# Reordering the attention tail and the router load of a linear-attention and mixture-of-experts kernel

## The edit

Seven moves in program order; no operation is added or taken out. The load of `in_router` is issued behind unit 1 of the weights instead of unit 3. On GpSimd and ScalarE the second tile's fourth quad comes ahead of the split of unit 1. On TensorE the denominators come ahead of the first numerator, and the second numerator ahead of the first projection. On VectorE the clamp of the denominators comes one masked score earlier, both quotients come ahead of the statistics, and both normalisations ahead of the copies of the transposed tokens. On ScalarE the second standard deviation comes ahead of the split of unit 4 and the first rounding.

```diff
--- before.py
+++ after.py
@@ -282,7 +282,7 @@
                 if u >= RAW_SLOTS:
                     sp.wait_ge(s_d, u + 1 - RAW_SLOTS)
                 sp.dma_start(raw[:, u % RAW_SLOTS, :], w_units[u]).then_inc(s_raw[u], 16)
-                if u == 3:
+                if u == 1:
                     sp.dma_start(in_router[:, :], router_in).then_inc(s_in_router, 16)
             sp.wait_ge(s_yo, 1)
             sp.dma_start(out[:, 0, :], yo[:, 0, :]).then_inc(s_out, 16)
@@ -324,8 +324,8 @@
             upper_weights(0)
             split_weights(0)
             causal_part(0)
+            causal_part(1)
             split_weights(1)
-            causal_part(1)
             for u in range(2, UNITS):
                 split_weights(u)
                 for v in POOL_LOWER_AFTER.get(u, ()):
@@ -390,8 +390,8 @@
 
             scores_copy(0)
             table(1, ACT.Sqrt)
+            scores_copy(1)
             split(1)
-            scores_copy(1)
             act.wait_ge(s_rdt, 1)
             S.activation(rdt[:, :].rearrange("p (g l) -> p g l", g=QUADS), rdtb, ACT.Copy).then_inc(s_rdtc, 1)
 
@@ -407,10 +407,10 @@
             split(2)
             split(3)
             deviation(0, 0)
+            S.activation(identr[:, :], ident, ACT.Copy).then_inc(s_idr, 1)
+            deviation(0, 1)
             split(4)
             tokens_upper(0)
-            S.activation(identr[:, :], ident, ACT.Copy).then_inc(s_idr, 1)
-            deviation(0, 1)
             split(5)
             tokens_upper(1)
             table(2, ACT.Silu)
@@ -551,26 +551,26 @@
             dve.wait_ge(s_cum, 1)
             V.scalar_tensor_tensor(prod[:, :], cum, zs[:, 0:1], fq[:, :], ALU.add, ALU.mult).then_inc(s_prod, 1)
             masked_scores(1, 0)
-            masked_scores(1, 1)
             dve.wait_ge(s_dent, 1)
             V.tensor_scalar(dmax[:, :], dent, 1e-6, None, ALU.max).then_inc(s_dmax, 1)
+            masked_scores(1, 1)
             dve.wait_ge(s_dmax, 1)
             V.reciprocal(rden[:, :], dmax[:, :]).then_inc(s_rden, 1)
             masked_scores(1, 2)
             divide(0)
+            divide(1)
             dve.wait_ge(s_y, 1)
             stats(0, 0, yb[0])
             moments(0, 0)
-            divide(1)
-            deviation(0, 0)
-            normalise(0, 0, yb[0], x1s[:, 0, :], s_x1)
             dve.wait_ge(s_y, 2)
             stats(0, 1, yb[1])
             moments(0, 1)
+            deviation(0, 0)
+            normalise(0, 0, yb[0], x1s[:, 0, :], s_x1)
+            deviation(0, 1)
+            normalise(0, 1, yb[1], x1s[:, 1, :], s_x1)
             tokens(0)
             tokens_lower(0)
-            deviation(0, 1)
-            normalise(0, 1, yb[1], x1s[:, 1, :], s_x1)
             tokens(1)
             tokens_lower(1)
             biased()
@@ -753,13 +753,13 @@
                                   att[:, t, g, P * h:P * h + P], start=False, stop=True, skip_group_check=True)
                 last.then_inc(s_numt, 1)
 
-            pe.wait_ge(s_sm, 1)
-            attended(0)
             pe.wait_ge(s_prod, 1)
             for g in range(QUADS):
                 last = mm(dent[QW * g:QW * g + QW, :], same_head_of, prod[:, DW * g:DW * g + DW], start=True, stop=True,
                           skip_group_check=True)
             last.then_inc(s_dent, 1)
+            pe.wait_ge(s_sm, 1)
+            attended(0)
             pe.wait_ge(s_rden, 1)
             pe.wait_ge(s_att_act, TILES)
             for g in range(QUADS):
@@ -773,9 +773,9 @@
                 pe.wait_ge(s_in_router, 16)
                 mm(yb[t], aot[:, t, :], wo, start=False, stop=True, skip_group_check=True).then_inc(s_y, 1)
 
+            attended(1)
             pe.wait_ge(s_rdtc, 1)
             output(0)
-            attended(1)
             output(1)
             keep_warm(2, bank[3])
```

## The computation

```python
def reference(...):                       # x: 4 x 512 x 128, float32
    x = _layernorm(x + _linear_attention(x, W_qkv, W_out))   # 16 heads of 8, chunked causal, elu + 1
    x = _layernorm(x + ffn(x))
...
    # attention: num = (q k^T * causal) v + q S ;  den = the same with ones for v
    out = num / jnp.maximum(den, 1e-06)[..., None]
    return out @ W_out.T
...
    # ffn: sigmoid router (top 4 of 8 groups, top 8 of 64 experts), 64 experts of width 88, shared one of 176
    routed = einsum('eth,te->th', vmap(_mlp)(Wg, Wu, Wd), rw)
    return routed + _mlp(x, Sg, Su, Sd)   # _mlp: silu(x Wg) * (x Wu) @ Wd
```

## Where the time went without the edit

| what | value |
|---|---|
| median of 3 runs | 85.69 us (85.27 to 86.9) |
| profiled execution, its own time | 85.42 us |
| its span (slowest core, core 2) | 83.6 us |
| spans of cores 0 to 7 | 83.1, 82.0, 83.6, 82.6, 83.5, 82.3, 80.9, 82.3 us |
| mean granted TensorE clock of cores 0 to 7 | 0.979, 0.979, 0.959, 0.979, 0.959, 0.979, 1.000, 0.977 |

### Profiler output for the unedited kernel

One profiled execution on the slowest core, in us unless ns is written; L12 is line 12 of the kernel. 1 busy time (PEld: TensorE's weight loads), 2 busy tenths in 40 slices (PEclk: granted clock), 3 DMA queues, 4 the chain that ended last, 5 costly groups with the idle time before them and its releaser, 6 DMA issues.

```text
span 83.6 us, 1898 instructions; the slowest of 8 cores (80.9 to 83.6 us)
## 1 busy us (share of the span) xinstructions
PE 72.4 (87%) x561; PEld 64.9 (78%) x561; DVE 52.1 (62%) x134; ACT 46.5 (56%) x92; POOL 40.9 (49%) x34
## 2 busy tenths in 40 slices
PE   2993998269928999999999999999999999999910
PEld 1481666158628999999999999999999999999800
DVE  0007587521552869866995537539888889599070
ACT  0749294343059568685522066677788766577220
POOL 5000280868232259888850027787778870606000
PEclk9999999995696599999999999999999999999999
DMA  0673989999998100000577969872000000000002
GB/s 4 186 187 112 288 149 292 299 289 336 291 291 324 51 0 0 8 0 0 188 184 159 235 140 316 206 188 90 0 0 0 12 0 4 0 0 0 0 0 63
DMA packets 4473, 10.22 MB, mean 122 GB/s; under 512 B 496, under 2 KB 1520, under 8 KB 4464
## 3 DMA queue, kind: packets, MB, share of 16 engines
q1 hardware_dynamic: 4320, 10.05, 42.9%
q10 hardware_dynamic: 144, 0.07, 0.3%
HBM read 9.98 MB, written 0.13 MB: 121 GB/s over the span
## 4 chain that ended last, share of the span: by engine, by line
PE 70%; DMA 16%; DVE 4%; SPq 3%; issue 2%; ACT 0%; DVEq 0%; ACTq 0%
PE psum L800 17%; PE psum L801 16%; PE psum L804 16%; PE psum L843 11%; DMA in_router<-router_in 11%; DMA in_const<-const_in 5%; PE psum L752 2%; SPq L284 2%; PE psum L851 2%; PE psum L774 1%; PE psum L771 1%; DVE yo L497 1%; DVE bns L485 1%; PE psum L689 1%; DVE rstd L493 1%
## 5 line engine op out<-in xcount | busy, mean ns | idle before, releaser
L315 POOL TENSOR_TENSOR wl<-raw,wh 128x512 fp32r<-128x512 f32 (+1 forms) x23 | 35.1, 1526 | 22.5 <-ACT wh L343 21.7
L800 PE MATMUL psum<-x1th,wh 128*128 128x256 f32 x92 | 28.4, 308 | 0.0
L801 PE MATMUL psum<-x1th,wl 128*128 128x256 f32 x92 | 26.6, 289 | 0.0
L804 PE MATMUL psum<-x1tl,wh 128*128 128x256 f32 x92 | 26.5, 288 | 0.0
L800 PEld LDWEIGHTS psum<-x1th,wh 128*128 128x128 f32 x92 | 18.2, 198 | 0.2
L801 PEld LDWEIGHTS psum<-x1th,wl 128*128 128x128 f32 x92 | 18.1, 197 | 0.2
L804 PEld LDWEIGHTS psum<-x1tl,wh 128*128 128x128 f32 x92 | 18.1, 197 | 0.0
L343 ACT ACTIVATE wh<-raw 128x512 fp32r<-128x512 f32 (+1 forms) x22 | 15.8, 723 | 1.2 <-DMA raw<-w_units 1.2
L424 ACT ACTIVATE qx<-psum 128x512 f32<-128x512 f32 x12 | 7.2, 599 | 9.0 <-PE psum L804 9.0
L843 PE MATMUL psum<-att,raw 128*128 128x256 f32 x44 | 11.0, 379 | 0.0
L424 ACT ACTIVATE gates<-psum 128x512 f32<-128x512 f32 x11 | 6.6, 599 | 7.6 <-PE psum L804 7.5
(11 more groups left out here) (128 smaller groups left out, 100.2 us busy)
## 6 DMA issues: line engine op xcount, KB each, us to landing
raw<-w_units SPq DMA_DIRECT2D x23, 384.0 KB, 8.0
in_pre<-pre_in SPq DMA_DIRECT2D x1, 208.5 KB, 4.3
in_a<-a_in SPq DMA_DIRECT2D x1, 192.0 KB, 2.5
in_b<-b_in SPq DMA_DIRECT2D x1, 130.5 KB, 2.5
in_xpre<-x_pre_in SPq DMA_DIRECT2D x1, 128.0 KB, 3.4
in_const<-const_in SPq DMA_DIRECT2D x1, 128.0 KB, 4.2
in_router<-router_in SPq DMA_DIRECT2D x1, 128.0 KB, 9.3
out<-yo SPq DMA_DIRECT2D x1, 64.0 KB, 1.5
```

The costliest lines, as they stand in the source:

```text
L315: G.tensor_tensor(wl[:, u % W_SLOTS, 0:width(u)], raw[:, u % RAW_SLOTS, 0:width(u)], wh[:, u % W_SLOTS, 0:width(u)].bitcast(f32), ALU.subt ...
L800: mm(dst, big, hi, start=start, stop=False, skip_group_check=True)
L801: mm(dst, small, hi, start=False, stop=False, skip_group_check=True)
L804: return mm(dst, big, lo, start=False, stop=stop, skip_group_check=True)
```

## On the chip

Change in run time: -4.6%.

The changed kernel takes 81.57 us (median), against 85.48 us for the kernel before on the same chip: a ratio of 0.954, 95% interval 0.947 to 0.961.

What follows compares the result with a forecast made beforehand. TensorE was taken as the bound, busy without a gap from the first gate product to 76.5 us. The serial chain ahead shortens by 2.9 us, of which 2.6 were counted, giving 83.1 us, range 81.7 to 84.5.

Steps and rivals of the forecast that it cites:

- the wait for in_router that goes: Output projection on the slowest core: its wait for in_router until 17.97 us disappears, as the load lands some 2.5 us sooner.
- the second numerator that keeps the full clock: TensorE, right behind the reciprocals' broadcast: the second numerator takes 1.1 us, where before its 1.89 us fell into a lowered clock.
- the round trip that the two normalisations share: Between projections and expert stage: both normalisations share one round trip to ScalarE; first gate product at about 22.8 us, 2.9 earlier.
- cores that are late for other reasons start it about 1.5 to 2 us earlier: Start of the expert stage (first gate product) on otherwise late cores: about 1.5 to 2 us earlier.
- moves only from 15.77 to about 15.4: Broadcast of the reciprocals: starts only slightly earlier, since the reciprocal still stands behind one more masked score.
- near 19.0: Output projection: both projections done near 19.0 us instead of 22.2.
- the first expert product 3.8 us behind that: First gate product at about 22.8 us, after projections done near 19.0; the upper rounding waits behind two weight splits.
- the 2.5 counted: Load of in_router: two 384 KB units fewer ahead of it, at about 300 GB/s, land it some 2.5 us sooner.
- on some core: First expert units: a clock dip expected again on some core, after a thin stretch while VectorE normalises.
- the 1.7 counted: First expert units: dip costs roughly 1.7 us; if most cores dip, time stays about 85.5 us (within 2%: 0.22).
- 2.9 us of chain down to 2.6: Slowest core: first gate product 2.9 us earlier, but only 2.6 us of gain counted, for a clock dip expected on some core.

## Looking back

### Why the prediction missed its range

The forecast was 83.1 us, 81.7 to 84.5; measured were 81.57 us, 0.13 us below the range. The direction and the place were right, and so were three mechanisms: the wait for in_router that goes, the second numerator that keeps the full clock, and the round trip that the two normalisations share. The sizes were too small, and one step failed.

The main cause of the gain: the serial chain of attention, projection and normalisation ahead of the expert stage got shorter, and the expert stage starts at 22.0 to 22.2 us on all eight cores instead of 24.4 to 27.0. From the slowest core of before to the slowest after that is 3.74 us: 0.8 ahead of the broadcast of the reciprocals, 2.7 from there to the second projection, and 0.25 behind it. What follows takes as long as before: from that start to the end of the span 57.9 us on the slowest core of before (83.6 less 25.74) and 57.9 on the slowest after (79.9 less 22.00); on the cores without a dip of the clock it is 56.5 to 56.6, before and after.

- The failed step: "cores that are late for other reasons start it about 1.5 to 2 us earlier". They start it 4.5 and 4.8 us earlier (core 0: 26.52 to 22.02; core 4: 26.99 to 22.22). By that step core 4 would have kept a span of 81.5 to 82.0 us (83.5 less 1.5 to 2) and held up the time of the whole chip; its span is 78.8. What made these two later than core 2, the slowest of before, was GpSimd's mask of one group of attention scores. It stood behind the split of weight unit 0, whose landing varies by core; the first numerator waits for the mask, and the denominators stood behind that numerator. So the reciprocals came at 16.05 and 16.16 us on cores 0 and 4, and at 14.78 on core 2. With the denominators in front, they start at 14.08 to 14.20 us on all cores, and the broadcast of cores 0 and 4 comes 1.9 and 1.65 us earlier. From there to the second projection these cores gain 2.8 and 3.25 us more, like core 2 with its 2.7; behind it they lose 0.1 to 0.2. The role of the mask and of the denominators is shown both ways: with GpSimd's mask alone moved ahead of unit 0 in the kernel before, the reciprocals came at 14.36 to 14.83 us on every core and the ratio to before was 0.974 (0.965 to 0.983); with the denominators put back in the changed kernel, the expert stage started 0.6 us later on a core with an early unit 0 and 2.05 us later on one with a late one. The trace of core 4 before has the mask in its place in GpSimd's order: the scores that it works on were copied by 11.49 us, and it began at 13.34, behind the split of unit 0. The Trainium skill says in "TensorE: Matmul & The Clock Gate", section "Architectural detail: the array is 16× 32×32, not 1× 128×128", that the queues of ScalarE and VectorE are strictly first in, first out, and GpSimd's too for each of its processors; this trace agrees.
- A mis-sized term: the broadcast of the reciprocals "moves only from 15.77 to about 15.4". It starts at 14.97 on the slowest core, and at 14.97 to 14.99 on five of eight. The reciprocal did stand behind one more masked score, but from the denominators at 12.81 through the clamp, that score and the reciprocal it takes 2.16 us to the broadcast, not the 2.6 that 15.4 implies.
- Two more terms were 0.2 us too large each: both projections done "near 19.0", 3.6 us behind the broadcast, and the first expert product 3.8 us behind that. The projections are done at 18.41 us, 3.4 behind the broadcast, and the product starts 3.6 behind that. The 1.1 us for the second numerator was right (1.08). With the second numerator put back behind the first projection, the way from the broadcast to the second projection was 4.34 us instead of 2.98, so the filled wait is worth 1.36 us. With the two normalisations put apart, the first expert product came 1.0 to 1.2 us later.
- In_router is no longer waited for, as forecast; before, three of eight cores waited 0.3 to 0.9 us for it, the slowest 0.65. It lands 4.7 us after its issue on the slowest core instead of 9.3. On core 2 it lands at 13.4 us instead of 17.8, 4.4 us sooner and not the 2.5 counted; the sum did not hang on that. This is read from the traces, and it was not undone by itself. "DMA: Bandwidth & Descriptors" in the Trainium skill, section "Queues, rings and completion order", says that the descriptors of one queue are taken in ring order on each engine; the shorter landing behind two units fewer agrees with it.
- The clock in the expert stage: a dip in the first expert units was foreseen "on some core" and came, on two cores in the profile (spans 79.9 and 79.8 us against 78.6), at 1.2 to 1.3 us each, not the 1.7 counted. The prediction took 2.9 us of chain down to 2.6 for it and the late cores. That was wrong: the slowest core of before had the same dip, so nothing was to be taken off.
- The clock in the second numerator: before, it fell on six of eight cores (1.88 to 1.94 us against 1.08). From broadcast to second projection it took 5.79 us on core 0, where it fell, and 4.28 on core 7, where it held; neither waited for in_router. With dummy products in TensorE's waits of the kernel before, the numerator took 1.08 us on all eight cores, that way took 4.33 us on core 5, and the ratio was 0.967 (0.952 to 0.981). After the change it is 2.98. So about 1.5 us of that way are the clock and 1.3 the order; on the slowest core of before it took 5.67 us, of which TensorE waited 0.65 for in_router. How much of the time is clock and how much order is not settled. Nor does the clock belong to one move: with only the denominators moved in the kernel before, the numerator kept 1.08 us on all eight cores, and with the denominators or the second numerator put back in the changed kernel, on seven of eight, in one profiled execution each.

The miss adds up: 0.8 us more in the chain than counted (0.4 ahead of the broadcast, 0.4 behind it), 0.3 us taken off in vain, and 0.2 us in the part of the time outside the span (85.42 less 83.6 before, 81.47 less 79.9 after) give the 1.3 us between the 2.6 forecast and the 3.9 measured. The other 0.2 us of the 1.5 between 83.1 and 81.57 is the kernel before itself, 85.69 us when the forecast was made and 85.48 beside the result.

### What to carry to other kernels

Where the time is that of the slowest of many cores, look at the late cores as well as the slowest one, and follow their lateness back to its source: here one weight transfer, through an in-order engine that did two unrelated jobs, reached a reciprocal several steps on. Put short work that starts a long dependent chain ahead of long work that can wait, and put the long work into the wait that follows. Moves that act on the same waits need not add up: the mask alone, the denominators alone and the dummy products alone each gave 2.6 to 3.3 per cent, on two chips, and the whole change 4.6. A cost that the slowest core already pays before the change is not to be taken off the gain.

### What the runs showed of the hardware

The granted clock fell in the kernel before although TensorE's longest wait ahead of it was 1.45 us on core 2. The windows of that core show it busy for 0.94 of 3.00 us, in 11 instructions, and the next stretch at 0.67 (the stretch and its length, then busy us and instructions of PE, PEld, DVE, ACT and POOL, then granted clock, DMA share and GB/s):

```profile
15.00:18.00 3.00, 0.94 (x11) 0.70 (x11) 1.17 (x3) 1.50 (x4) 2.21 (x3) 1.00 1.00 299
18.00:20.70 2.70, 2.70 (x39) 2.20 (x39) 0.48 (x2) 0.82 (x2) 2.40 (x3) 0.67 0.96 319
```

Cores 6 and 7 of before were busy for 1.08 of the same 3.00 us and kept the full clock. After the change that stretch is nearly full (2.91 us on core 5), and the thin one is 18.00 to 20.70. Core 5 after the change:

```profile
18.00:20.70 2.70, 1.30 (x8) 0.60 (x7) 1.96 (x9) 1.31 (x4) 1.62 (x2) 1.00 0.97 291
...
22.50:25.70 3.20, 3.20 (x17) 3.20 (x17) 1.84 (x20) 2.03 (x6) 1.49 (x2) 0.50 0.99 333
```

and core 6:

```profile
18.00:20.70 2.70, 1.29 (x8) 0.61 (x7) 1.96 (x9) 1.31 (x4) 1.75 (x2) 1.00 0.98 308
...
22.50:25.70 3.20, 3.20 (x29) 3.20 (x29) 1.83 (x19) 3.08 (x8) 1.57 (x2) 1.00 1.03 301
```

The same thin stretch (1.30 and 1.29 us busy) was followed on core 5 by 3.2 us at 0.50, the lower of TensorE's two clock levels (1.2 and 2.4 GHz), and on core 6 by full clock: 17 products against 29 in the same 3.2 us. So the same program can lose or keep 1.3 us from core to core, and one execution's profile shows only which cores had the dip that time: in the execution of 81.67 us six of eight had spans of 79.7 to 80.0 us and a mean clock of 0.977 to 0.979, in the second one of 81.47 us one core did. The time hardly moves with their number, as the slowest core sets it.
